# Attention scores in four row groups of TensorE, the ends of the attention loop in another order, and expert weights asked for by a count of Gelus

### What is the reference?

```python
# x (4, 1024, 256), ctx (4, 77, 256), mask (4, 77); H = 16 heads of 16; E = 48, S = 4, cap = 128
def attention(query, ctx, mask):
    Q, K, V = heads(query @ Wq), heads(ctx @ Wk), heads(ctx @ Wv)
    scores = einsum('bhqd,bhkd->bhqk', Q, K) / 4
    scores = where(mask == 0, -inf, scores)
    scores = where(triu(ones(1024, 77), k=1), -inf, scores)
    return einsum('bhqk,bhkd->bhqd', softmax(scores), V).merge_heads() @ Wo

def experts(x):
    xf = x.reshape(4096, 256)
    vals, idx = top_k((xf @ Wr.T).T, cap)            # 128 tokens of each of 48 experts
    w, xg = softmax(vals), xf[idx]
    h = gelu(einsum('ecd,esdm->ecsm', xg, W1) + b1)  # W1 (48, 4, 256, 256)
    y = (einsum('ecsm,esmk->ecsk', h, W2) + b2).reshape(48, cap, 256) * w
    return zeros_like(xf).at[idx].add(y)             # scatter with addition

x = x + tanh(g_xattn) * attention(layernorm(x), ctx, mask)
x = x + tanh(g_ffn) * experts(layernorm(x))
```

### What was edited?

It has three parts.

Scores: the keys are kept in a block form with two heads to each group of 32 rows (128 rows by 2 x 77 columns for each half). Eight matmuls of 32 rows and 154 columns take the place of four of 128 rows and 308, 308, 154 and 462 columns; row group g writes to bank g. ScalarE copies all 1,232 scores of a row to SBUF. VectorE takes the minimum of each head from there, GpSimd subtracts, ScalarE takes the exponential in one operation. The normalisation ahead of the query projection moves from ScalarE to GpSimd. The results of the value product lie behind the scores in banks 0 and 1.

Order: the first tiles' statistics are taken four at a time, and wait for two pieces of x, not four; the last two or three steps have an order of their own, with the ordering of earlier picks spread between. All loops over tiles are written out.

Weights: a piece of expert e is asked for when a count of Gelus is reached that rises evenly with the piece's number, never earlier than its room is free.

```diff
+ROWS = 32
+RG = P // ROWS
+HR = ROWS // DK
+WIDE = KC * HR * NK
+def paced(e, piece):
+    free = NM * (e - W) + 2 * min(piece, S - 1) + 2
+    return max(free, NM + (NM * (E - W + 8) * ((S + 1) * (e - W) + piece)) // ((S + 1) * (E - W)))
...
                 for sl in range(S):
-                    sp.wait_ge(s["h_act"], NM * (e - W) + 2 * sl + 2)
+                    sp.wait_ge(s["h_act"], paced(e, sl))
                     load_w1(e, sl)
+                sp.wait_ge(s["h_act"], paced(e, S))
                 sp.wait_ge(s["y2_ps"], e - W + 1)
                 load_w2(e)
...
+            def subtract_top(t):
+                v = t % 2
+                pool.wait_ge(s["top_done"], t + 1)
+                p = prob[:, v, :].rearrange("p (h k) -> p h k", h=H)
+                pool.tensor_tensor(p, top[:, v, :].rearrange("p (h a) -> p h a", a=1).broadcast_to([P, H, NK]), p,
+                                   ALU.subtract).then_inc(s["p_sub"], 1)
...
+            def tops(t):
+                v = t % 2
+                dve.wait_ge(s["s_out"], t + 1)
+                if t >= 2:
+                    dve.wait_ge(s["p_sub"], t - 1)
+                dve.tensor_reduce(top[:, v, :], prob[:, v, :].rearrange("p (h k) -> p h k", h=H), AX.X, ALU.min
+                                  ).then_inc(s["top_done"], 1)
...
-                    dve.tensor_reduce(top[:, v, 0:FEW], few, AX.X, ALU.min).then_inc(s["top_done"], 1)
...
-                    dve.tensor_reduce(top[:, v, FEW:].rearrange("p (q h) -> p q h", q=2), many, AX.X, ALU.min
-                                      ).then_inc(s["top_done"], 1)
...
-                    dve.tensor_tensor(p, top[:, v, FEW:].rearrange("p (q h a) -> p q h a", q=2, a=1)
-                                      .broadcast_to([P, 2, MANY, NK]), many, ALU.subtract).then_inc(s["s_sub"], 1)
...
+                if there(k, SLAG):
+                    t, v = k - SLAG, (u + SLAG) % 2
+                    act.wait_ge(s["s_ps"], t + 1)
+                    if t >= 2:
+                        act.wait_ge(s["pt_ps"], 3 * (t - 1))
+                    act.activation(prob[:, v, :].rearrange("p (c g x) -> p g c x", c=KC, g=RG), score_out, ACT.Copy
+                                   ).then_inc(s["s_out"], 1)
...
-                    for h in range(FEW):
-                        act.activation(prob[:, v, h * NK:(h + 1) * NK], score_ps[:, 0, h * NK:(h + 1) * NK], ACT.Exp,
-                                       bias=top[:, v, h:h + 1], scale=-1.0).then_inc(s["p_exp"], 1)
...
-                    act.activation(prob[:, v, FEW * NK:], prob[:, v, FEW * NK:], ACT.Exp).then_inc(s["p_exp"], 1)
...
+                    act.wait_ge(s["p_sub"], t + 1)
+                    act.activation(prob[:, v, :], prob[:, v, :], ACT.Exp).then_inc(s["p_exp"], 1)
...
+                    if t >= 1:
+                        pe.wait_ge(s["s_out"], t)
+                    if there(k, DLAG + 1):
+                        pe.wait_ge(s["o_ready"], k - DLAG)
+                    if there(k, GLAG + 1):
+                        pe.wait_ge(s["lg_sb"], k - GLAG)
+                    masked = t % 8 == 0
+                    for c in range(KC):
+                        for g in range(RG):
+                            mm = pe.matmul(score_out[:, g, c, :], qT[ROWS * g:ROWS * (g + 1), v, c, :],
+                                           kblk[ROWS * g:ROWS * (g + 1), t // 8 * KC + c, :], start=(c == 0),
+                                           stop=(not masked and c == KC - 1), skip_group_check=True)
```

More of the change, by code:

```diff
@@ L394, in file, with normalise @@
+            def normalise(t, u, ln, i, to, done):
+                pool.tensor_scalar(to[:, u, :], xall[:, t, :], ln[1][:, i, 0:1], ln[3][:, i, 0:1], ALU.subtract,
+                                   ALU.mult).then_inc(s[done], 1)
             def file(q, v):
                 pool.wait_ge(s["places"], RS * q + RS)
[L397 removed]
+                pool.tensor_copy(lval_by_step[:, q:q + 1, :], m8[:, v:v + 1].rearrange("p a r w -> p a (r w)")
@@ L398, in file @@
                                  ).then_inc(s["filed"], 1)
-                pool.tensor_copy(lidx_by_step[:, one(q, 1), :], i8[:, v:v + 1].rearrange("p a r w -> p a (r w)")
+                pool.tensor_copy(lidx_by_step[:, q:q + 1, :], i8[:, v:v + 1].rearrange("p a r w -> p a (r w)")
                                  ).then_inc(s["filed"], 1)
[L402 to L405, removed]
-                if past(k, PICK + 1):
[L407 to L419, removed]
+            def first_rstd(g):
+                rstd(g, SETS * g, SETS, ln1, "aggr1", SETS * g + SETS, "var1", "rstd1")
+            def subtract_top(t):
[4 more added lines that the diff above has]
+                                   ALU.subtract).then_inc(s["p_sub"], 1)
@@ new lines, in step @@
+            def step(k):
+                if there(k, GLAG):
+                    t = k - GLAG
+                    rstd(2 * t, t % 2, 1, ln2, "aggr2", t + 1, "var2", "var2")
+                    pool.wait_ge(s["var2"], 2 * t + 2)
+                    pool.tensor_scalar(ln2[3][:, t % 2, 1:2], ln2[1][:, t % 2, 0:1], ln2[3][:, t % 2, 0:1], -1.0, ALU.mult,
+                                       ALU.mult).then_inc(s["rstd2"], 1)
+                if there(k, SLAG):
+                    subtract_top(k - SLAG)
+                if there(k, 0):
+                    if k >= 2:
+                        pool.wait_ge(s["xT_ps"], k - 1)
+                    pool.wait_ge(s["rstd1"], k // SETS + 1)
+                    normalise(k, k % 2, ln1, k, xn, "xn_ready")
+                if k + 1 < NT // SETS:
+                    first_rstd(k + 1)
+                if past(k, PICK + 1):
+                    file(k - PICK - 1, (k - PICK - 1) % 2)
@@ L420, in _ @@
+            first_rstd(0)
+            for k in range(NT + GLAG):
+                step(k)
             q = NT + GLAG - PICK - 1
@@ L604, in step, with statistics @@
[L604 to L608, removed]
-                if there(k, SLAG):
[L611 to L614, removed]
-                    dve.tensor_reduce(top[:, v, 0:FEW], few, AX.X, ALU.min).then_inc(s["top_done"], 1)
+            def statistics(g):
+                if g % 2 == 0:
+                    for i in range(2):
+                        dve.wait_ge(x_in[g + i], 16)
+                for i in range(SETS):
+                    if g:
+                        dve.wait_ge(s["aggr1"], SETS * (g - 1) + i + 1)
+                    dve.bn_stats(ln1[0][:, i, :], xall[:, SETS * g + i, :]).then_inc(s["stat1"], 1)
+                for i in range(SETS):
+                    dve.wait_ge(s["stat1"], SETS * g + i + 1)
+                    dve.bn_aggr(ln1[1][:, SETS * g + i, :], ln1[0][:, i, :]).then_inc(s["aggr1"], 1)
@@ L616, in step, with second_aggr @@
+            def second_aggr(t):
+                dve.wait_ge(s["stat2"], t + 1)
+                dve.bn_aggr(ln2[1][:, t % 2, :], ln2[0][:, t % 2, :]).then_inc(s["aggr2"], 1)
+            def step(k):
+                q, at = k - PICK, (k - PICK) % LT
+                picking = k >= PICK
+                if there(k, SLAG):
+                    tops(k - SLAG)
                 if picking:
@@ L642, in step @@
                     most_of(q, at, 2)
+                if there(k, DLAG):
+                    weighted(k - DLAG)
+                if picking:
                     places_of(q, at, 1)
                     take_out(q, at, 2)
[L645 to L655, removed]
+                if there(k, OLAG):
+                    first_sum(k - OLAG)
                 if picking:
                     most_of(q, at, 3)
[L658 to L664, removed]
                 if there(k, OLAG):
[L667 to L670, removed]
+                    second_stats(k - OLAG)
                 if picking:
@@ L673, in step, with last_step @@
                 if there(k, OLAG):
-                    dve.wait_ge(s["x1_ready"], apart(dve, s, t + 1))
-                    dve.bn_stats(ln2[0][:, v, :], xall[:, one(t, 1), :]).then_inc(s["stat2"], 1)
-                elif draining:
-                    order_some()
+                    second_aggr(k - OLAG)
                 if picking:
                     take_out(q, at, 3)
-                if there(k, OLAG):
-                    dve.wait_ge(s["stat2"], apart(dve, s, t + 1))
-                    dve.bn_aggr(ln2[1][:, v, :], ln2[0][:, v, :]).then_inc(s["aggr2"], 1)
+            def last_step(k):
+                q, at = k - PICK, (k - PICK) % LT
+                most_of(q, at, 0)
+                places_of(q, at, -1)
+                take_out(q, at, 0)
+                order_some()
+                if there(k, OLAG):
+                    first_sum(k - OLAG)
+                most_of(q, at, 1)
+                if there(k, OLAG):
+                    second_stats(k - OLAG)
+                places_of(q, at, 0)
+                if there(k, OLAG):
+                    second_aggr(k - OLAG)
+                take_out(q, at, 1)
+                order_some()
```

(183 more changed lines are left out.)

167 lines of the change are left out of this document (56 added, 111 removed).

### Where does the old version spend its time?

One profiled execution on the slowest core, in us unless ns is written; L12 is line 12 of the kernel. 1 busy time (PEld: TensorE's weight loads), 2 busy tenths in 40 slices (PEclk: granted clock), 3 DMA queues, 4 the chain that ended last, 5 costly groups with the idle time before them and its releaser, 6 DMA issues. The chain is left out here.

```text
span 682.4 us, 14911 instructions
## 1 busy us (share of the span) xinstructions
PE 577.8 (85%) x4510; PEld 503.4 (74%) x4510; DVE 391.3 (57%) x1284; ACT 303.4 (44%) x879; POOL 259.9 (38%) x440
## 2 busy tenths in 40 slices
PE   5789999999999999996100499999999898899992
PEld 3568888888888888884000499998888787799991
DVE  2747679999999999999999022222212212222221
ACT  0246666666666666662002044443333333334440
POOL 3255631111111111111210665565555556467531
PEclk9779999999999999996555599999999999999996
DMA  8990000200020002000741199999999899873322
GB/s 237 359 358 21 17 17 16 78 17 15 15 77 15 16 11 77 15 22 16 241 137 38 46 270 295 273 290 253 256 258 270 215 280 249 232 186 57 57 28 23
DMA packets 79704, 91.35 MB, mean 134 GB/s; under 512 B 8453, under 2 KB 53158, under 8 KB 79654
## 3 DMA queue, kind: packets, MB, share of 16 engines
q1 hardware_dynamic: 67455, 76.88, 34.2%
q0 software_dynamic: 10752, 12.64, 11.9%
q10 hardware_dynamic: 1447, 1.18, 0.8%
HBM read 75.21 MB, written 15.47 MB: 133 GB/s over the span
## 5 line engine op out<-in xcount | busy, mean ns | idle before, releaser
L966 ACT ACTIVATE probT<-score_ps,b1T 128x128 f32<-128x128 f32 x384 | 109.5, 368 | 186.0 <-PE score_ps L1172 186.0
L1172 PE MATMUL score_ps<-xT,w 128*128 128x128 f32 x1024 | 134.5, 286 | 0.5 <-DVE xT L824 0.5
L1172 PEld LDWEIGHTS score_ps<-xT,w 128*128 128x128 f32 x1024 | 128.1, 200 | 2.6 <-DVE xT L824 0.9
L841 DVE TENSOR_SCALAR x<-bank,meta 128x256 f32<-128x256 f32 x48 | 23.2, 483 | 169.9 <-DMA out_dram<-x,meta 147.0
L460 POOL DMA_INDIRECT out_dram<-x,meta x48 | 77.5, 1616 | 97.7 <-DVE x L841 73.4
L1061 PE MATMUL score_ps<-kblk,qT 128*128 (+3 forms) x256 | 80.0, 452 | 2.6 <-DVE prob L631 1.3
L387 POOL TENSOR_SCALAR ln_var<-ln_mv 128x1 f32<-128x1 f32 x64 | 14.1, 220 | 176.0 <-DVE ln_mv L682 146.7
L1107 PE MATMUL score_ps<-proj,probT 124*128 (+4 forms) x640 | 74.3, 273 | 0.0
L1107 PEld LDWEIGHTS score_ps<-proj,probT 124*128 124x128 f32 (+1 forms) x640 | 74.0, 192 | 0.1
L1061 PEld LDWEIGHTS score_ps<-kblk,qT 128*128 128x128 f32 x256 | 44.7, 197 | 26.6 <-issue 18.9
L442 POOL DMA_INDIRECT meta<-table,slot_of x48 | 47.3, 986 | 32.5 <-DMA table<-prob 18.1
(11 more groups left out here) (180 smaller groups left out, 981.9 us busy)
## 6 DMA issues: line engine op xcount, KB each, us to landing
w<-in_L_ffn_W_dram SPq DMA_DIRECT2D x160, 256.0 KB, 4.2
xall<-in_L_ffn_W_dram SPq DMA_DIRECT2D x60, 256.0 KB, 4.2
proj<-in_L_ffn_W_dram SPq DMA_DIRECT2D x20, 256.0 KB, 4.0
xall<-in_x_dram SPq DMA_DIRECT2D x8, 512.0 KB, 10.3
normed<-x SPq DMA_DIRECT2D x32, 128.0 KB, 1.7
out_dram<-xall SPq DMA_DIRECT2D x8, 512.0 KB, 3.4
table<-prob ACTq DMA_DIRECT2D x2, 384.0 KB, 4.9
meta<-table,slot_of POOLq DMA_INDIRECT x48, 3.9
```

What stands on the lines that cost most here:

```text
L966: act.activation(hT[:, e % 2, m, :], h_psum[e % 2][:, m, :], ACT.Gelu, bias=b1T[:].rearrange("p n c -> p (n c)")[:, NM * e + m:NM * e + m + 1]
L1172: mm = pe.matmul(h_psum[e % 2][:, m, :], w1[e % W][:, sl, k, c::2], xgT[:, e % 2, k, :], start=(k == 0), stop=(k == KC - 1))
```

### How fast was the old version?

| what | value |
|---|---|
| median of 3 runs | 679.0 us |
| the profiled execution | 684.21 us, span 682.4 us |
| TensorE (PE) busy | 577.8 us, 85% |
| VectorE (DVE) busy | 391.3 us, 57% |
| ScalarE (ACT) busy | 303.4 us, 44% |
| GpSimd (POOL) busy | 259.9 us, 38% |
| data moved | 91.35 MB, mean 134 GB/s |
| granted TensorE clock, mean | 0.922 of full speed |

### Faster or slower?

The edit saved 2.9% of the run time.

The changed kernel takes 659.4 us (median of 4 runs, 655.85 to 662.85); the kernel before takes 678.3 us beside it. The ratio is 0.9707, with a 95% interval of 0.9663 to 0.9751. It is faster by 18.9 us, where 48 us were forecast (679.0 to 631), and 659.4 lies just above the range's end of 658.

What follows compares the result with a forecast made beforehand. TensorE and VectorE were both taken as full in the attention loop, so both had to shorten. From 679 us, 31 for attention, 13 for experts and 4 for start and drain gave 631 us, range 606 to 658.

Steps and rivals of the forecast that it cites:

- scores of 0.6 to 0.8 us a tile: TensorE, attention loop: four 32-row groups writing four banks side by side leave a quarter of the columns' time, from 2.39 us.
- extra operations of 1.3, 1.4, 2.5 and 1.3 us: Attention tile's serial chain: ScalarE copy, VectorE minimum, GpSimd subtraction, ScalarE exponential; about 6.6 us with semaphores.
- TensorE needs 6.9 us a tile: Attention loop: TensorE's time per tile, from 8.57 us, once the scores run side by side.
- VectorE needs 7.0 us a tile: Attention loop: 8.26 us become about 7.0 as the 1.11 us subtraction leaves and one minimum replaces two.
- a tile takes 7.3: Attention loop: 7.3 us a tile expected, against 8.57 before, with the serial chain just under the engines' 7.
- 25 tiles x 1.25 = 31 us: Attention loop: total gain forecast, 1.25 us on each of 25 tiles.
- the first tiles gain little: Start of the attention loop: the first tiles have no picking on VectorE, so only 25 tiles were counted.
- experts 13 us faster: Expert stretch: spreading weight pieces shortens scatters but adds traffic under the last third, leaving 13 of 18 us.
- start and drain 4 us: Start and drain of the kernel: about 4 us gained together.
- The way to the other side: Attention: row groups serial, subtraction 4.5 us or more, 9 us a tile; late weights eat experts' gain; 690 us; slower 0.04.

### Why was the prediction right in its direction and too large?

**Main cause of the gain: the scores run side by side.** In the changed kernel the eight score matmuls of a tile, over 32 rows each, take 0.81 us of TensorE, where the four over 128 rows took 2.39 before. With the same kernel but the keys in 128-row blocks they took 2.34 us, a tile took 9.17 us instead of 7.83, and the kernel 695.6 us instead of 659.4 (678.3 before the change). So the keys in row groups bring 36 us (31 in tiles 8 to 31, 5 at the start, where fewer key blocks are prepared), and the spread weight loads bring 5 us (664.5 us without them). All the rest of the change costs 22 us by difference (695.6 - 678.3 + 5), as it measures with 128-row keys: a tile there took 9.17 us, where the kernel before took 8.57. The row groups alone in the kernel before were not run; VectorE was busy 57.82 of 60 us there, so they may have brought little without the work that leaves VectorE, but that is not shown. The Trainium skill, TensorEngine Tiling (Array Packing), Key Properties, says that separate tiles of the array can load weights and multiply in parallel; the traces agree, for the same eight matmuls take 0.81 us over 32 rows each and 2.34 us over 128.

**Forecast: scores of 0.6 to 0.8 us a tile, and extra operations of 1.3, 1.4, 2.5 and 1.3 us. Held.** They measured 0.81, and 1.20, 1.43, 2.25 and 1.22.

**Forecast: TensorE needs 6.9 us a tile. Missed by 0.8 us.** This step took the saving off the old tile and left the rest as it was. With most of the minimum taken off VectorE, so that TensorE was free to set the pace, a tile still took 7.69 us. Two things were missed. The scores took 1.44 us less from their start to the next block's (2.18 us before, 0.74 after), where 1.7 us was taken off. And TensorE's other blocks took about 0.6 us more than before: 0.3 us of it is the wait for the turned x, which now stands on ScalarE behind the new 1.20 us copy, 0.1 us more goes to the query projection and 0.1 to the output projection (from one block's start to the next, 1.00 for 0.89 and 1.06 for 0.96), and 0.05 to the turn behind the scores. The same page of the Trainium skill, under the same heading, says "Mode switching requires drain". What a switch costs by itself no run here separates, but it is little: the block ahead of the scores took 1.06 us and the one behind 0.27 (medians), where with 128-row keys they took 1.00 and 0.22.

**Forecast: VectorE needs 7.0 us a tile, and a tile takes 7.3. Missed by 0.5 us; this is the largest wrong term.** VectorE bounds the changed loop at 7.83 us: with two statistics operations added that nothing waits for, 0.66 us together, its minima in most tiles stood 8.49 us apart, and TensorE stood waiting for VectorE's weighted values. The step took whole durations off VectorE, 1.11 us for the subtraction and 0.15 for one minimum in place of two. In fact its busy time fell by 0.86 us a tile, from 8.26 to 7.40, and its idle time rose from 0.31 to 0.43. Two things were left out. VectorE starts an operation that waits for nothing some 0.08 us ahead of the end of the one before, so two operations fewer free 0.16 us less than they last. And the operations that went, or moved, had stood between short ones that depend on each other: the subtraction between a replacement and a maximum, the second minimum between a maximum and a replacement, a maximum between the reciprocal and the weighted values. Before the change:

```profile
249.08 0.43 DVE L571 MAX8 m<-work 112x8 f32<-112x256 f32 x1
249.43 0.41 DVE L662 TENSOR_TENSOR o_sb<-score_ps,den 128x256 f32<-128x256 f32 x1
```

After it the weighted values start 0.04 us behind the end of the reciprocal, not 0.08 ahead of an end, and replacements and maxima 0.09 to 0.14 us behind the operation that they read. That is the other 0.24 us of busy time and the 0.12 us of idle time. With two index searches put into such places a tile took 7.72 us, which is TensorE's bound again. So 25 tiles x 1.25 = 31 us became 23 tiles x 0.74 = 17 us: 14 us of the forecast 48 that did not come.

**Forecast: the first tiles gain little. They lost 4 us, and could have gained 6.** The forecast gave their order no term. Tiles 0 to 8 took 70.7 us, not 66.6. VectorE and GpSimd did the statistics of later tiles first, TensorE waited up to 1.4 us for a normalised tile, and behind that its granted clock fell: 0.87 in the mean of 60 to 100 us, where it was 1.00 before the change. With these statistics behind the urgent work the clock was 1.00, the eight tiles took 60.8 us, and the kernel 647.9 us, 11.5 us less.

**Forecast: experts 13 us faster. Measured 8.5 us in the profiled executions, and 5 us as the median time that spreading the loads is worth; right mechanism, half the size.** Scatter intervals fell from 6.36 to 5.71 us in the first 31, but rose from 4.84 to 5.57 us in the last 16, where before the change hardly any weights were left to load (the last were asked for some 10 us into them). The forecast named this return, and made it 5 us of 18; it was 12 of 20. (It counted 1,733 matmuls where the profile has 1,733 records, two to a matmul; its ratio stays the same.)

**Forecast: start and drain 4 us. Measured 6.9** (4.6 at the start, 2.3 behind the last tile), in the profiled executions.

These terms, 17 - 4 + 8.5 + 6.9, make up the 28 us between the two profiled executions. The medians are only 19 us apart, and where the other 9.5 us lie no trace shows.

The way to the other side that was named, row groups one after another with a serial chain of 9 us, did not come: GpSimd's subtraction took 2.25 us beside VectorE, and the exponentials waited for their place on ScalarE, not for it. But its first half would have been enough: with the eight matmuls over 128 rows each, whose 2.34 us stand on TensorE, a tile took just that, 9.17 us, and the kernel was slower.

### What carries over to other kernels?

When the bound engine's longest operation is taken away, look at what stood around it: independent work between two dependent short operations was hiding their latency, and a sum of busy times misses that. Two engines within 0.2 us of each other set a floor together, so price both after the change, with each block's wait for its input in the new order and not only the block that got shorter. In a software pipeline, work for later tiles must be behind the work that the next engine waits for; in the first tiles here a lower granted clock followed waits of 1.4 us, and together they cost some 10 us.

### What did the runs show of the hardware?

**A copy on VectorE stood still while GpSimd subtracted.** In the changed kernel with two statistics operations added behind each minimum, the copy of the logits had a mean of 1,906 ns in its seven instances from 100 to 320 us; in the changed kernel it takes 0.28 us. With the added operations (`spare`):

```profile
205.59 0.74 DVE L681 BATCH_NORM_STATS2 spare<-proj 128x6 f32<-128x256 f32 x2
206.25 1.91 DVE L585 COPY work<-logit 112x256 f32<-112x256 f32 x1
```

```profile
205.76 2.25 POOL L421 TENSOR_TENSOR prob<-top,prob 128x1232 f32<-128x1232 f32 x1 [0.46 <-DVE top L640]
```

The copy ends at 208.16, 0.15 us behind the subtraction (208.01). In the changed kernel it starts ahead of the subtraction; a shift of 0.7 us decides:

```profile
191.86 0.28 DVE L583 COPY work<-logit 112x256 f32<-112x256 f32 x1
```

```profile
192.02 2.25 POOL L419 TENSOR_TENSOR prob<-top,prob 128x1232 f32<-128x1232 f32 x1 [0.46 <-DVE top L638]
```

The Trainium skill, SBUF — State Buffer, Who interferes with whom, calls the port pair that VectorE and GpSimd share an exclusive lock, which a copy can need and an operation with one input outside the two-port modes does not; the trace agrees, for the copy stood until the subtraction's end and the maxima and searches beside the subtractions of other tiles kept their 0.42 us. The copy comes once in four tiles, and every fourth interval between VectorE's minima was 10.07 us or more, 1.6 us above the usual 8.49. Behind it TensorE waited for the weighted values, and its granted clock fell:

```profile
211.99 0.81 PE L1143 MATMUL score_ps<-keyroom,qT 32*128 32x154 f32 x16 [2.36 <-DVE o_sb L653]
```

```profile
212.00:218.00 6.00, 6.00 (x49) 5.84 (x50) 5.77 (x20) 3.81 (x7) 3.23 (x4) 0.72 0.08 25
```

Why single intervals were longer still, up to 11.54 us, stays open.

**The granted clock fell for 8 us in the first tiles.** In the changed kernel TensorE was busy 4.43 of 6.00 us from 64 to 70 us, at 1.00; then the clock averaged 0.57 from 70 to 78 us, which is nearly all at the lower of the two levels, 1.2 GHz:

```profile
64.00:70.00 6.00, 4.43 (x49) 3.92 (x42) 3.80 (x12) 3.29 (x7) 3.09 (x6) 1.00 0.01 3
70.00:78.00 8.00, 8.00 (x47) 6.41 (x48) 3.17 (x12) 3.76 (x8) 2.67 (x2) 0.57 0.05 17
```

In those 8 us TensorE shows as fully busy and works at about half the pace: the same block of value products took 2.19 us at 70.19 and 1.20 us at 58.05.
